# Front of an attention and feed-forward block: normalisation on ScalarE, composed query-key and value-output weights, another order of row fetches and magnitudes

**Profiler page.** The page is one execution under the profiler, slowest core; times in us unless marked ns, Lnnn a source line. Parts: engine busy times, 40 slices in busy tenths (PEclk is TensorE's granted clock), DMA queues, the critical chain, the costliest instruction groups (busy, mean ns, idle before and its releaser), DMA issues.

```text
span 836.9 us, 18454 instructions
## 1 busy us (share of the span) xinstructions
PE 756.0 (90%) x7290; PEld 356.2 (43%) x7294; DVE 318.8 (38%) x771; ACT 616.8 (74%) x783; POOL 130.2 (16%) x138
## 2 busy tenths in 40 slices
PE   3999879999999999999999999999968997989870
PEld 1555433333333333333333333333854755657360
DVE  7899830011011001101100110110865678676674
ACT  1554469999999999999999999998044453573411
POOL 5332230000000000000000000000110144433333
PEclk9999989999999999999999999999979999999995
DMA  4476564574366346416623641600000000001011
GB/s 146 164 137 196 178 143 63 58 97 58 61 72 78 44 56 76 59 20 75 76 31 45 76 55 23 76 0 0 1 1 0 1 1 25 26 0 51 0 51 50
DMA packets 43918, 49.62 MB, mean 59 GB/s; under 512 B 9334, under 2 KB 31295, under 8 KB 43879
## 3 DMA queue, kind: packets, MB, share of 16 engines
q1 hardware_dynamic: 42742, 48.81, 34.1%
q10 hardware_dynamic: 1136, 0.31, 0.2%
HBM read 31.93 MB, written 17.17 MB: 59 GB/s over the span
## 4 chain that ended last, share of the span: by engine, by line
PE 64%; DVE 16%; issue 7%; ACT 6%; DMA 2%; SPq 1%; POOL 1%; another core or an unknown queue 1%; POOLq 0%; DVEq 0%; ACTq 0%
PE psum L1283 26%; PE psum L1267 24%; PE psum L1400 5%; ACT region L626 4%; PE psum L1373 2%; DVE region L1002 2%; PE psum L1323 2%; DMA qk_parts<-comb 2%; PE psum L1346 1%; DVE amax L817 1%; DVE comb L816 1%; DVE ln_v_stats L758 1%; PE psum L1192 1%; DVE vall L1037 1%; DVE ln_t_stats L758 1%
## 5 line engine op out<-in xcount | busy, mean ns | idle before, releaser
L626 ACT ACTIVATE region<-psum 128x1024 f32<-128x1024 f32 x512 | 469.5, 1143 | 5.6 <-PE psum L1267 5.6
L1283 PE MATMUL psum<-region 128*32 128x512 f32 x2048 | 270.0, 599 | 3.1 <-ACT region L626 0.8
L1267 PE MATMUL psum<-region 99*32 99x512 bf16 x4096 | 270.3, 382 | 2.3 <-issue 2.3
L1267 PEld LDWEIGHTS psum<-region 99*32 99x32 bf16 x4096 | 116.9, 96 | 214.6 <-issue 149.4
L912 DVE STREAM_TRANSPOSE region<-psum 128x512 f32<-128x512 f32 x32 | 22.9, 717 | 422.9 <-PE psum L1283 422.8
L1283 PEld LDWEIGHTS psum<-region 128*32 128x32 f32 x2048 | 53.7, 109 | 89.1 <-ACT region L626 55.7
L494 POOL COPY region<-vall 128x512 f32 (+1 forms) x16 | 9.7, 613 | 403.2 <-PE psum L1283 403.1
L1400 PE MATMUL psum<-w,vall 128*128 128x256 f32 x320 | 71.0, 380 | 0.0
L1373 PE MATMUL psum<-region,w 128*128 128x512 f32 x128 | 62.6, 612 | 5.0 <-DVE vall L1037 5.0
L1400 PEld LDWEIGHTS psum<-w,vall 128*128 128x128 f32 x320 | 60.6, 190 | 10.6 <-issue 2.4
L706 ACT ACTIVATE region<-region,shift_v,ln_v_rstd 128x256 f32<-128x256 f32 x32 | 16.6, 589 | 55.4 <-DVE shift_v L1086 55.4
(11 more groups left out here) (139 smaller groups left out, 622.7 us busy)
## 6 DMA issues: line engine op xcount, KB each, us to landing
region<-qk_parts SPq DMA_DIRECT2D x192, 128.0 KB
qk_parts<-comb SPq DMA_DIRECT2D x48, 256.0 KB, 3.0
xall<-in_L_attn_x SPq DMA_DIRECT2D x8, 512.0 KB, 3.5
out<-region SPq DMA_DIRECT2D x8, 512.0 KB, 2.9
w<-in_L_ffn_W SPq DMA_DIRECT2D x1, 512.0 KB
w<-in_L_ffn_W SPq DMA_DIRECT2D x2, 256.0 KB
shift_parts<-zeros SPq DMA_DIRECT2D x1, 384.0 KB, 2.3
region<-shift_parts SPq DMA_DIRECT2D x14, 24.0 KB
```

What stands on the lines that cost most here:

```text
L626: act.activation(probs[:, s % PROBS, :], bank(2 * SLOT[s], 2), ACT.Exp, scale=SCALE).then_inc(exp_done, 1)
L1267: ins = pe.matmul(bank(2 * SLOT[s] + c)[strip:strip + 32, :], krows[g][0:ROWS, j, kt * P + strip:kt * P + strip + 32], qrows[g][0:ROWS, j, ...
L1283: ins = pe.matmul(bank(6 + c)[j * 32:(j + 1) * 32, :], vst[g][:, kt, j, :], probs[:, (m * JH + j) % PROBS, c * CHUNK:(c + 1) * CHUNK], sta ...
```

**Timings so far.**

| | before |
|---|---|
| median of 3 runs | 839.87 us (838.36 to 842.03) |
| profiled execution, its own time | 838.64 us |
| span of the profiled execution | 836.9 us |
| PE busy | 756.0 us (90%) |
| ACT busy | 616.8 us (74%) |
| DVE busy | 318.8 us (38%) |
| POOL busy | 130.2 us (16%) |

**Task.**

```python
xn = layernorm(x)
xd = (xn @ W_down).reshape(b, t, 16, 16)
keys = einsum('bthk,hik->bthi', xd, tokeys) * 16 ** -0.25
queries = einsum('bthk,hik->bthi', xd, toqueries) * 16 ** -0.25
values = einsum('bthk,hik->bthi', xd, tovalues)
attn = softmax(einsum('bqhs,bkhs->bhqk', queries, keys))
out = einsum('bhqk,bkhs->bqhs', attn, values).reshape(b, t, 256) @ W_unify + b_unify
x = x + layernorm(out)
x = x + layernorm(ffn(layernorm(x)))
```

**Patch.** Five things change. ScalarE normalises (scale and shift in one activation; GpSimd works out the shift) in place of VectorE. The query and key weights are multiplied together ahead of the chunks, so that one matmul gives the queries and the down-projected rows serve as keys; the value weights are multiplied into W_unify, so that the down-projected rows, transposed, serve as values. The first row fetches are issued behind the stores of batch 1. The magnitudes are taken from the first bf16 parts, all four in one operation a chunk, and the third parts in one operation as well. In the last chunk the magnitudes are taken one by one, ahead of the rests. The diff, cut to its core:

```diff
 
         xn = part([P, 2, CT, E], start=REGION - 4 * CT * E)
         xnT = part([P, U, CHUNK])
-        xdT = part([P, U, CHUNK])
+        wu = part([P, U, E], start=REGION // 2)
+        xdT = part([P, 2, U, CHUNK], start=REGION - 4 * CT * E - 2 * U * CHUNK)
 
         qrows = [part([P, JH, T], BF16, start=0 if g == 0 else None) for g in range(GROUPS)]
         krows = [part([P, JH, T], BF16) for g in range(GROUPS)]
...
 
             def store_parts(b):
                 for c in range(CHUNKS):
-                    sp.wait_ge(l_ready, 2 * U * (CHUNKS * b + c + 1))
+                    sp.wait_ge(l_ready, CHUNKS * b + c + 1)
                     for w in range(2):
                         for r in range(PARTS):
                             sp.dma_start(
...
 
 
             store_parts(0)
+            store_parts(1)
             for c in range(CHUNKS):
                 sp.wait_ge(parts_stored[c], 16 * 2 * PARTS)
             row_loads(sp, 0, 0, rows_loaded[0], False)
-            with sp.Fori(1, B) as b:
+            with sp.Fori(2, B) as b:
                 store_parts(b)
             row_loads(sp, 0, 1, rows_loaded[1], False)
             for c in range(CHUNKS):
...
             def chunk_root(i, c, used=None):
                 if used is not None:
                     pool.wait_ge(xn_ready, used)
-                inverse_root(ln_x, i, slice(CT * c, CT * c + CT))
+                cols = slice(CT * c, CT * c + CT)
+                inverse_root(ln_x, i, cols)
+                pool.wait_ge(ln_x.rstd_ready, i + 1)
+                pool.tensor_tensor(shift_x[:, cols], ln_x.mean[:, cols], ln_x.rstd[:, cols],
+                                   ALU.mult).then_inc(shift_x_ready, 1)
 
             def maximum_ones(g):
 
...
             for c in range(CHUNKS):
                 chunk(B - 1, c, True)
 
-            more_constants()
             pool.wait_ge(v_copied, U * B * CHUNKS)
             pool.wait_ge(ones_ready, 2 * GROUPS)
 
...
 
             for g in range(GROUPS):
                 values(0, g, True)
+            more_constants()
             with pool.Fori(1, NPAIR) as n:
                 for g in range(GROUPS):
                     values(n, g, False)
...
                     act.dma_start(tok[:, k, u, :],
                                   w[u * P // S:(u + 1) * P // S].rearrange("h i k -> (h i) k")).then_inc(w_attn, 16)
 
-            for k in range(3 * U):
-                act.wait_ge(bdT_done, 3 * U)
-                act.copy(bd[:, k, :], psum[:, 4 * BANK + k * P:4 * BANK + (k + 1) * P]).then_inc(bd_ready, 1)
+            act.dma_start(wu[:, :, :], W_unify.rearrange("(u p) e -> p u e", p=P)).then_inc(w_attn, 16)
+
+            def normalise(b, c):
+                j = CHUNKS * b + c
+                if not isinstance(j, int) or j >= CHUNKS:
+                    act.wait_ge(t_done, U * (j - 1))
+                    act.sem_inc(held, 1)
+                act.wait_ge(shift_x_ready, j + 1)
+                for t in range(CT):
+                    k = CT * c + t
+                    ins = act.activation(xn[:, c % 2, t, :],
+                                         xall[:, bass.ds(TILES * b + k, 1), :].rearrange("p n e -> p (n e)"),
+                                         ACT.Identity, bias=shift_x[:, k:k + 1], scale=ln_x.rstd[:, k:k + 1])
+                ins.then_inc(xn_ready, 1)
+
+            normalise(0, 0)
+            act.wait_ge(bd_done, 1)
+            act.copy(bd[:, :, :], bank(4)[:, 0:U * P].rearrange("p (u k) -> p u k", u=U)).then_inc(bd_ready, 1)
+            act.wait_ge(bd_done, 2)
+            act.copy(wvu[:, :, :], bank(5).rearrange("p (u e) -> p u e", u=U)).then_inc(bd_ready, 1)
 
             def transposed(i):
                 for u in range(U):
...
                     act.copy(xnT[:, u, :], bank(u)).then_inc(xnT_copied, 1)
 
             transposed(0)
+            normalise(0, 1)
 
             def chunk(b, c, first, last):
                 i = CHUNKS * b + c
+                if not first:
+                    act.wait_ge(rest_ready, 2 * U * (i - 1))
+                    act.sem_inc(held, 1)
                 for u in range(U):
                     act.wait_ge(wd_done, U * i + u + 1)
-                    act.copy(xdT[:, u, :], bank(2 + u)).then_inc(xdT_copied, 1)
+                    act.copy(xdT[:, c, u, :], bank(2 + u)).then_inc(xdT_copied, 1)
                 if not (last and c == CHUNKS - 1):
                     transposed(i + 1)
                 if not first:
                     act.wait_ge(parts_stored[c], 16 * 2 * PARTS * b)
+                    act.wait_ge(h_taken, i - 1)
+                    act.sem_inc(held, 1)
                 for k in range(2 * U):
-                    act.wait_ge(qk_done, 2 * U * i + k + 1)
-                    act.copy(parts[c][:, (k // U) * PARTS, k % U, :], bank(4 + k)).then_inc(h_ready, 1)
+                    if k < U:
+                        act.wait_ge(q_done, U * i + k + 1)
+                    act.copy(parts[c][:, (k // U) * PARTS, k % U, :], bank(4 + k if k < U else k)).then_inc(h_ready, 1)
                 for u in range(U):
                     act.wait_ge(v_done, U * i + u + 1)
                     act.sem_inc(held, 1)
                     act.copy(vall[:, bass.ds(U * b + u, 1), c * CHUNK:(c + 1) * CHUNK].rearrange("p n t -> p (n t)"),
-                             bank(2 + u)).then_inc(v_copied, 1)
+                             bank(6 + u)).then_inc(v_copied, 1)
+                if not last:
+                    act.sem_inc(held, 1)
+                    normalise(b + 1, c)
 
             for c in range(CHUNKS):
                 chunk(0, c, True, False)
...
                     act.activation(probs[:, s % PROBS, :], bank(2 * SLOT[s], 2), ACT.Exp,
                                    scale=SCALE).then_inc(exp_done, 1)
 
+            act.wait_ge(rest_ready, 2 * U * B * CHUNKS)
             exps(0, True)
             with act.Fori(1, NPAIR) as n:
                 exps(n, False)
...
             ins.then_inc(dconsts, 1)
 
             def chunk_statistics(b, c):
+                if not isinstance(b, int) or b:
+                    dve.wait_ge(shift_x_ready, CHUNKS * (b - 1) + c + 1)
                 dve.wait_ge(x_loaded, 16 * (CHUNKS * b + c + 1))
                 statistics(ln_x, CHUNKS * b + c, slice(CT * c, CT * c + CT),
-                           lambda t: xall[:, bass.ds(TILES * b + t, 1), :].rearrange("p n e -> p (n e)"), True)
-
-            def normalise(b, c, first):
-                j = CHUNKS * b + c
-                if not first:
-                    dve.wait_ge(t_done, U * (j - 1))
-                dve.wait_ge(ln_x.rstd_ready, j + 1)
-                for t in range(CT):
-                    ins = dve.tensor_scalar(
-                        xn[:, c % 2, t, :],
-                        xall[:, bass.ds(TILES * b + CT * c + t, 1), :].rearrange("p n e -> p (n e)"),
-                        ln_x.mean[:, CT * c + t:CT * c + t + 1], ln_x.rstd[:, CT * c + t:CT * c + t + 1], ALU.subtract, ALU.mult)
-                ins.then_inc(xn_ready, 1)
-
-            def first_rests(b, c, first):
+                           lambda t: xall[:, bass.ds(TILES * b + t, 1), :].rearrange("p n e -> p (n e)"), True,
+                           sign=-1.0)
+
+            def first_rests(b, c, first, ks=range(2 * U)):
 
                 i = CHUNKS * b + c
                 if not first:
-                    dve.wait_ge(l_ready, 2 * U * i)
-                for k in range(2 * U):
+                    dve.wait_ge(l_ready, i)
+                for k in ks:
                     w, u = divmod(k, U)
                     dve.wait_ge(h_ready, 2 * U * i + k + 1)
-                    dve.tensor_tensor(rest[:, k, :], bank(4 + k), parts[c][:, w * PARTS, u, :], ALU.subtract)
-                    dve.tensor_reduce(amax[:, bass.ds(CHUNKS * b + c, 1), k:k + 1].rearrange("p n k -> p (n k)"),
-                                      bank(4 + k), X, ALU.max,
-                                      apply_absolute_value=True).then_inc(rest_ready, 1)
+                    whole = bank(4 + u) if w == 0 else xdT[:, c, u, :]
+                    dve.tensor_tensor(rest[:, k, :], whole, parts[c][:, w * PARTS, u, :],
+                                      ALU.subtract).then_inc(rest_ready, 1)
+
+            def magnitudes(b, c):
+
+                dve.tensor_reduce(amax[:, bass.ds(CHUNKS * b + c, 1), :].rearrange("p n (w u) -> p (n w) u", w=2),
+                                  parts[c].rearrange("p (w r) u t -> p w r u t", w=2)[:, :, 0], X, ALU.max,
+                                  apply_absolute_value=True).then_inc(h_taken, 1)
+
+            def last_magnitudes():
+
+                i = CHUNKS * B - 1
+                for k in range(2 * U):
+                    dve.wait_ge(h_ready, 2 * U * i + k + 1)
+                    ins = dve.tensor_reduce(amax[:, i, k:k + 1], parts[CHUNKS - 1][:, (k // U) * PARTS, k % U, :], X,
+                                            ALU.max, apply_absolute_value=True)
```

(79 more changed lines are left out.)

**After the run.** Faster: a run takes 0.77% less time than it did.

The changed kernel takes 833.46 us (median of 7 runs, 833.02 to 836.13) against 839.77 us for the kernel before (7 runs): the ratio is 0.9923, with an interval of 0.9902 to 0.9943. That is 6.3 us less, and inside the forecast range of 824 to 838 us. The profiled execution took 834.3 us of its own, with a span of 832.6 us, so the profiled pair differs by 4.3 us.

The account below looks back on a forecast made before the run. It took a TensorE and ScalarE loop and a nearly full VectorE to bound the first 111 us; chunks -9, start +2, tail about -2 us were summed as about -8.5 us, giving 831.5 us, 8 in 10 between 824 and 838.

Parts of the forecast that it names:

- two limits: Per front chunk of about 11 us: TensorE and ScalarE loop almost level with VectorE, busy 9.75 of 10 us.
- Its way to a slower kernel: Front: ScalarE limits at over 11.3 us a chunk, stores stall behind row fetch; about 846 us; slower by over 0.5%: 0.10.
- The size of the chunk's gain: Front chunks: seven periods of 11.0 us each become about 9.7 us, -9 us in all.
- the tail of copies on ScalarE: End of each front chunk: 0.7 us to the second query copy's end, then four key and value copies of 0.6 us.
- The start: Before the first matmul: slower normalisation on ScalarE, one more GpSimd step, 256 KB more weights; about +2 us.
- The tail: Last chunk: four magnitudes stand ahead of the bound instead of eight operations of about 0.6 us; gains about 2 us.
- The row fetch: Front: fetching rows later may remove a wait for stores or move it a batch on; nothing booked.

**Why the prediction was right, and which of its steps missed.**

**The outcome and its cause.** The forecast was 831.5 us (824 to 838) with 0.70 for faster by over 0.5%; measured are 833.46 us against 839.77 us, 0.8% less. The cause is the shorter chunk of the front (the part ahead of the attention, which works through eight chunks of 512 tokens): 11.03 us before and 9.13 us after from one down-projection to the next. It needs both halves of the change: with normalisation alone put back on VectorE the chunk is 11.23 us on average and the kernel takes 842.57 us (VectorE then has somewhat more to do than before, 2.54 us for four normalisations instead of 1.67 us); with the query matmuls and value transposes issued twice, so that TensorE has its old load, the chunk is 10.84 us and the kernel takes 840.46 us. The prediction said that two limits stood almost level, a loop of TensorE and ScalarE and a full VectorE, and that the change eases both. That held. It put VectorE at about 9 us a chunk; 9.89 of 10 us in a chunk of 9.13 us is 9.0 us. Its way to a slower kernel had two parts: ScalarE did not become the limit (busy 8.13 of 10 us), but stores did stall behind the row fetch.

**The size of the chunk's gain.** It put the new chunk at 9.7 us, saving 9 us over seven periods. The chunk is 9.13 us, and six such periods save 11.4 us against the 11.02 us that the six took on average before (about 0.6 us of it is a store wait that the kernel before had). The term that was too long is the tail of copies on ScalarE: 0.7 us and four times 0.6 us from the last query matmul to the next projection, 3.1 us in all, where the trace has 48.10 - 45.38 = 2.7 us; and transposes overlap the projection, so that queries begin 4.46 us behind the projection's start, not 4.8 us. The queries took 1.95 us, not 1.8 us.

**The start.** It booked +2 us for a dearer start. The extra GpSimd step takes 0.20 us (at 12.85 us), ScalarE's first normalisation ends at 15.15 us, and the first projection starts at 17.86 us as it did (17.91 us). The +2 us were not there. The second chunk's projection came only 0.59 us earlier, though: the first projection itself took 6.62 us instead of 5.52 us, and why is not shown (with 35 tiny matmuls ahead of it, it took 5.42 us).

**The tail.** It booked -2 us. From the last projection to the flag it is 12.41 us instead of 13.40 us; as that projection itself was 1.66 us slower at the half clock, the rest of the stretch gave about 2.6 us. With the row fetches a batch later the projection took 3.70 us and the stretch 10.75 us, 2.65 us less than before. Right, a little small; that it is the order of the magnitudes is read from the traces, no run takes that part alone.

**The row fetch: the step that failed.** It said that fetching later might take away a wait for stores or move it a batch on, and booked nothing. The wait did move a batch (two chunks) on; what failed is its price of nothing. ScalarE waited 4.84 us instead of 3.1 us, the chunk became 4.1 us longer (about 0.6 us before), and the projection behind it took 1.66 us more at a granted clock of 0.52. A shorter chunk leaves less time for the stores behind the fetch, and the runs fit that: with the chunk at 10.84 us (matmuls issued twice) and the same order of fetches no wait for stores was left; with normalisation back on VectorE and uneven chunks, 2.6 us of it stayed. With the fetch moved yet a batch on, the wait was gone and the flag that the attention waits for came 5.7 us earlier, but a longer branch behind the flag (6.87 us) left 831.47 us, not clear of the changed kernel. With the fetch where it was before, the kernel took 835.04 us, with one wait of 6.3 us: what this part of the change is worth, 1.6 us between the medians, cannot be told from nothing.

**What the prediction did not have.** TensorE's branch behind the flag (it jumps over code that this input does not need) takes 3.55 us instead of 0.35 us, so that the first score matmul comes 4.84 us behind the flag instead of 1.56 us. The block of code behind the branch was fetched at 103.29 us, when the branch (102.07 us) stood waiting; before, a block came at 103.11 us, 8 us ahead of the branch. With 140 instructions put ahead, so that the code lies about where it lay, the branch takes 0.37 us, in one run with semaphore increments and in one with tiny matmuls. The Trainium skill states in "Runtime: NRT & Kernel Launch", section "Instruction fetch mechanics", that a taken branch whose target is not in the window of code already fetched forces a transfer before execution goes on; by that rule, the traces agree (3.53 to 6.87 us with the transfer behind the branch, 0.35 to 0.37 us with it ahead). The short branch did not make the kernel faster: with the 140 as tiny matmuls the first score matmul came 3.07 us earlier and the kernel took 833.89 us. In its profiled execution the second attention step took 3.6 us longer, with TensorE idle while another block of code was fetched; with the 140 as semaphore increments that step lost nothing (58.67 us), so what brings this about stays open.

**The sum.** Six shorter chunks -11.4, store wait +4.1, start -0.6, last chunk to flag -1.0, branch +3.3, attention and the rest +1.3: -4.3 us in the profiled pair, -6.3 us in the medians; the 2 us between them stand in no row. The forecast's own terms, -9 and +2 and -2, add up to -9 us, not to the -8.5 us written there. It hit its range partly by luck: a gain that was set too small, and a start that was set too dear, met two costs that were set at nothing.

**What to carry to other kernels.**

Where two engines stand level, work out what each part of a change does to both: here either part alone gave nothing (842.57 and 840.46 us against 839.77 us) and both gave 1.9 us a chunk. When a loop gets faster, look again at every transfer that had just fitted into it; here the stores behind a bulk fetch in one queue came late, and the wait cost 4.1 us instead of 0.6 us. A program that loses instructions can move the point at which its code is fetched: here a jump went from 0.35 to 3.55 us. Look for such a cost in the time that no engine explains.

**What the runs showed of the hardware.**

- The branch record of TensorE's sequencer was 0.35 to 0.37 us in the four programs where a block of code had been fetched 5.6 to 20 us ahead of it, and 3.53 to 6.87 us in the four where one was fetched while it stood. The block is 16 KB (one packet of 0.02 MB on the instruction queue). With the 16 DMA engines nearly empty its transfer started 1.2 us behind the branch (share 0.01 in 100 to 106 us); with rows and stores filling them (share 1.08 in 96 to 104 us) 4.5 us behind it.
- A pause of TensorE cost twice here: around the pause of 5.93 us the granted clock was 0.52 (85 to 90 us), its half level, and the next projection took 5.36 us instead of 3.70 us; behind a pause of 7.49 us, with the row fetches a batch earlier, it took 5.20 us.
